# Four scaled transposed arrangements for the quaternion rotation, and attention scores in 64x64 tiles

## The edit

The rotation of sequences 2 to 8. With the features on the partitions, output group o is a sum of four terms, group (o + m) mod 4 scaled by one number per feature, each put where its output group stands. So the sequence is transposed in four arrangements (groups 0 1, 1 2, 2 3 and 3 0; the last is put together by GpSimd in `x30`), eight 128x128 transposes for `load` and eight for `rotate`. ScalarE writes the first arrangement to `xT`, scaled, and VectorE adds the other three, scaled, by one operation each for each half. `x1T` is no longer written for these sequences, and the fetch of the next one waits for `rotate`.

The scores. The 128 queries are taken in two halves, and each half is multiplied with the 192 keys that it can see (in the first window 64 or 128) instead of 256 (128): four products on 64 rows and 64 columns of TensorE instead of two on 64 rows and 128 columns. The keys of four windows are kept side by side (`kT`), and the order of previous and current keys is the same for all windows. The score banks are cleared once, since parts of them are now read by the mask without being written.

```diff
-                            for c in range(DC):
-                                o = bank(u + c, i)
+                            for m in range(2):
+                                o = bank(u + m, i)
                                 for k in range(NW):
-                                    mm = pe.transpose(o[:, k * P:(k + 1) * P], x1tok[:, k, c * P:(c + 1) * P],
+                                    mm = pe.transpose(o[:, k * P:(k + 1) * P], x1tok[:, k, m * K:m * K + P],
                                                       ident[:, :])
...
                         elif kind == "rotate":
-                            wait_taken(pe, st["load_use"] - 1, i)
-                            wait_taken(pe, st["load_use"], i)
-                            for co in range(DC):
-                                o = bank(u + co, i)
-                                for c in range(DC):
-                                    mm = pe.matmul(o[:, :], rot[:, c, co * P:(co + 1) * P], x1T[:, c, :],
-                                                   start=(c == 0), stop=(c == DC - 1))
+                            pe.wait_ge(wrapped, at(st["load"] - 1, i, LOADS))
+                            for m in range(2, 4):
+                                o = bank(u + m - 2, i)
+                                for k in range(NW):
+                                    in_ = x1tok[:, k, P:D] if m == 2 else x30[:, k, :, :].rearrange("p a d -> p (a d)")
+                                    mm = pe.transpose(o[:, k * P:(k + 1) * P], in_, ident[:, :])
                                 mm.then_inc(proj_full, 1)
...
-                            n = 2 * P if w else P
+                            k0 = (w - 1) * P if w else 0
                             for hh in range(2):
-                                for par in range(2):
-                                    head = head_of(2 * st["g"] + par, hh)
-                                    r = slice(DH * par, DH * par + DH)
-                                    mm = pe.matmul(sc[(g + par) % 4][:, hh, 0:n], qT[r, head // 2, :],
-                                                   kT[r, head // 2, :, :].rearrange("p a b -> p (a b)")[:, 0:n],
-                                                   start=True, stop=True)
-                                    if hh == 1:
-                                        mm.then_inc(s_full, 1)
+                                for half in range(2):
+                                    a0, a1 = (half * QH, half * QH + 3 * QH) if w else (0, (half + 1) * QH)
+                                    for par in range(2):
+                                        head = head_of(2 * st["g"] + par, hh)
+                                        r = slice(DH * par, DH * par + DH)
+                                        mm = pe.matmul(sc[(g + par) % 4][half * QH:(half + 1) * QH, hh, a0:a1],
+                                                       qT[r, head // 2, half * QH:(half + 1) * QH],
+                                                       kT[r, head // 2, :, :].rearrange("p a b -> p (a b)")[:, k0 + a0:k0 + a1],
+                                                       start=True, stop=True)
+                                        if hh == 1 and half == 1:
+                                            mm.then_inc(s_full, 1)
...
-                        if kind in ("load", "rotate"):
+                        if kind == "load":
+                            o = wait_full(a, u, i)
                             for c in range(DC):
-                                o = wait_full(a, u + c, i)
-                                dst = x1T[:, c, :] if kind == "load" else xT[s][:, c, 1:T + 1]
-                                a.copy(dst, o[:, :]).then_inc(taken(u + c, i), 1)
+                                ins = a.activation(xT[s][:, c, 1:T + 1], o[:, :], ACT.Copy, scale=rot_by[:, c, 0:1])
+                            ins.then_inc(taken(u, i), 1)
...
+                        elif kind == "load":
+                            n = st["load"]
+
+                            pool.wait_ge(mixed, at(n, i, LOADS, NW, NW))
+                            if st["rotate_use"] is not None:
+                                wait_full(pool, st["rotate_use"], i)
+                            pool.tensor_copy(x30[:, :, 0, :], x1tok[:, :, 3 * K:4 * K])
+                            pool.tensor_copy(x30[:, :, 1, :], x1tok[:, :, 0:K]).then_inc(wrapped, 1)
...
+                        elif kind in ("load", "rotate"):
+                            for m in range(1, 2) if kind == "load" else range(2, 4):
+                                n = u + m if kind == "load" else u + m - 2
+                                o = wait_full(v, n, i)
+
+                                wait_taken(v, n - 1, i)
+                                for c in range(DC):
+                                    x_ = xT[s][:, c, 1:T + 1]
+                                    ins = v.scalar_tensor_tensor(x_, o[:, :], rot_by[:, c, m:m + 1], x_, ALU.mult, ALU.add)
+                                ins.then_inc(taken(n, i), 1)
...
+                            if st["turn_use"] is not None:
+                                wait_full(v, st["turn_use"], i)
```

More of the change, by code:

```diff
@@ L42 @@
 MW = K + E
-N_MADE = 18
+N_MADE = 16
 L = 2
@@ L48 @@
 HID = D * 4 * 2 // 3
+QH = P // 2
 HJ = [P] * ((HID - P // 2) // P) + [(HID - P // 2) % P, P // 2]
@@ L152 @@
 VECTOR_LATER = {"down": -1, "fin": 6, "fin.0": 7, "fin.1": 5, "fin.2": 1, "fin.3": -3, "gate": 1, "gate.0":
-                -6, "gate.4": 0, "gate.5": 0, "gelu": -22, "hnorm": -3, "load": -3, "mean": -2, "norm.0": -3,
[1 row of a table added]
                 "norm.2": 2, "norm.3": -2, "out": -1, "pick": -1, "qkv": 3, "qkv.0": -1, "qkv.1": 0, "qkv.2":
[1 row of a table removed]
[1 row of a table added]
                 "score.1.1": 3, "score.2.0": -3, "score.2.1": 3, "score.3.0": 1, "square_sum.0": 1,
@@ L237, in number @@
         st["outs"] = c.take("outs", kind == "out" and st["wins"][-1] == NW - 1)
-        for what in ("qkv", "turn", "wo", "gate", "value", "load", "lead"):
+        for what in ("qkv", "turn", "wo", "gate", "value", "load", "rotate", "lead"):
             st[what + "_use"] = c.n.get("last_" + what)
@@ L308, in build @@
         ident_bf = sb("ident_bf", [P, P], BF16)
-        mask = sb("mask", [P, 2, 2 * P])
+        mask = sb("mask", [P, 2 * P])
         tabs = sb("tabs", [P, L, 4, NW, DH])
         rot = sb("rot", [P, DC, D])
+        rot_by = sb("rot_by", [P, DC, 4])
         wqkv = sb("wqkv", [P, L, DC, 3 * INNER])
@@ L578, in _ @@
                     pool.memset(below[:, :], 0.0).then_inc(made, 1)
-                    pool.memset(mask[:, :, :], 0.0).then_inc(made, 1)
+                    pool.memset(mask[:, :], 0.0).then_inc(made, 1)
                     pool.memset(earlier[:, :], 1.0).then_inc(made, 1)
@@ L587, in _ @@
                               ).then_inc(made, 1)
-                    pool.wait_ge(made, N_MADE - 7)
+                    pool.wait_ge(made, N_MADE - 5)
                     pool.affine_select(out=earlier[:, :], in_=earlier[:, :], compare_op=ALU.is_gt, fill=0.0,
@@ L596, in _ @@
                                        base=0, pattern=[[1, K]], channel_multiplier=-1).then_inc(made, 1)
-                    for par in range(2):
[L598 to L604, removed]
+                    cur, prev = mask[:, P:2 * P], mask[:, 0:P]
+                    pool.affine_select(out=cur, in_=cur, compare_op=ALU.is_ge, fill=MASKED, base=0,
+                                       pattern=[[-1, P]], channel_multiplier=1).then_inc(made, 1)
+                    pool.affine_select(out=prev, in_=prev, compare_op=ALU.is_ge, fill=MASKED, base=0,
+                                       pattern=[[1, P]], channel_multiplier=-1).then_inc(made, 1)
                     n = [0]
@@ L660, in _ @@
                         for c in range(DC):
+                            for m in range(4):
+                                pool.tensor_copy(rot_by[p0:p0 + K, c, m:m + 1],
+                                                 coef[p0:p0 + K, 2 * c + half, (m + half) % 4:(m + half) % 4 + 1])
                             for o in range(4):
@@ L1319, in build @@
             x1T = sb("x1T", [P, DC, T])
+            x30 = sb("x30", [P, NW, 2, K])
             raw = sb("qkraw", [P, 2, 2, INNER])
@@ L1329, in build @@
             qT = sb("qT", [P, IC, P])
-            kT = sb("kT", [P, IC, 2, P])
+            kT = sb("kT", [P, IC, NW, P])
             nm = sb("nm", [P, 4, 2])
@@ L1358, in build @@
             edge = sem("edge")
+            cleared = sem("cleared")
             summed = sem("summed")
@@ L1385, in build @@
             reloaded = sem("reloaded")
+            wrapped = sem("wrapped")
             picked = [sem(f"picked{w}") for w in range(NW)]
@@ L1460, in one @@
                             fetch(1)
-                        elif st["kind"] == "load" and st["load"] % 2 == 0:
-                            wait_full(sp, st["use"] + 1, i)
```

(14 more changed lines are left out.)

## The program it belongs to

```python
# rotation: the 256 features are 4 groups of 64 (w, x, y, z); the spectral gate is one
# number per feature, so the filter is a scaling
x_right = hamilton(x_filtered, q_right_conj)
x_rotated = hamilton(q_left_n, x_right)      # output group o = sum over m of coef[o, m] * group m
...
# local attention: windows of 128 tokens, 8 heads of 64, all in float32
sim = einsum('bhwid,bhwjd->bhwij', bq, bk)   # 128 queries; keys of this window and of the one before
mask = (i < j) | (i > j + WINDOW) | (j == -1)
attn = softmax(where(mask, -max, sim))
out = einsum('bhwij,bhwjd->bhwid', attn, bv)
```

## Baseline

| | |
|---|---|
| Time, median of 3 runs (range) | 1802.65 us (1801.23 to 1803.29) |
| Time of the profiled execution | 1800.33 us |
| Its span, first to last instruction | 1798.6 us |
| Mean granted TensorE clock | 0.961 of full speed |
| PE busy (share of the span) | 1660.5 us (92%) |
| DVE busy | 1064.6 us (59%) |
| ACT busy | 876.0 us (49%) |
| POOL busy | 166.6 us (9%) |
| Chain that ended last, by engine | PE 70%, DVE 6%, ACT 3%, issue 3% |

### Profiler output for the unedited kernel

One profiled execution on the slowest core, in us unless ns is written; L12 is line 12 of the kernel. 1 busy time (PEld: TensorE's weight loads), 2 busy tenths in 40 slices (PEclk: granted clock), 3 DMA queues, 4 the chain that ended last, 5 costly groups with the idle time before them and its releaser, 6 DMA issues.

```text
span 1798.6 us, 26075 instructions
## 1 busy us (share of the span) xinstructions
PE 1660.5 (92%) x8263; PEld 987.0 (55%) x8265; DVE 1064.6 (59%) x2981; ACT 876.0 (49%) x2129; POOL 166.6 (9%) x278
## 2 busy tenths in 40 slices
PE   5879997699999999999999999999999999999996
PEld 2568885455555555555555555555455555555565
DVE  7763332666665666566656665666665656565652
ACT  2213332456363646373736373737363737373731
POOL 5024432110100010000100010001000000000000
PEclk8759998899999999999999999999999999999998
DMA  8725443120100011101100111001001010000010
GB/s 239 277 62 145 126 126 95 48 63 17 33 29 7 19 63 28 46 12 32 29 13 15 61 32 48 13 28 32 13 15 57 13 36 13 13 13 13 13 36 12
DMA packets 97969, 89.12 MB, mean 50 GB/s; under 512 B 22772, under 2 KB 83784, under 8 KB 97720
## 3 DMA queue, kind: packets, MB, share of 16 engines
q1 hardware_dynamic: 89000, 75.82, 13.4%
q0 software_dynamic: 5344, 10.72, 2.4%
q10 hardware_dynamic: 3504, 1.06, 0.2%
HBM read 67.38 MB, written 20.19 MB: 49 GB/s over the span
## 4 chain that ended last, share of the span: by engine, by line
PE 70%; DVE 6%; ACT 3%; issue 3%; DMA 0%; POOL 0%; ACTq 0%; DVEq 0%; POOLq 0%
PE pj L1550 18%; PE pj L1630 17%; PE pj L1636 8%; PE pj L1608 6%; PE ob L1599 5%; PE sp L1584 4%; PE sp L1574 4%; PE pj L1558 3%; PE pj L1540 1%; DVE ssum L1819 1%; DVE xc L1882 1%; PE pj L1618 1%; PE pj L1614 1%; PE pj L1642 1%; ACT qksq L1687 1%
## 5 line engine op out<-in xcount | busy, mean ns | idle before, releaser
L1550 PE MATMUL pj<-wqkv,xT 128*128 128x512 f32 x768 | 343.6, 597 | 0.6 <-ACT xT L1672 0.6
L1630 PE MATMUL pj<-xsq,w 128*128 128x512 f32 (+3 forms) x748 | 321.0, 576 | 7.4 <-DVE hid L1902 4.5
L1711 ACT ACTIVATE prob<-prob,nm 128x256 f32<-128x256 f32 (+1 forms) x512 | 239.2, 468 | 73.5 <-DVE nm L1842 73.3
L1550 PEld LDWEIGHTS pj<-wqkv,xT 128*128 128x128 f32 x768 | 144.8, 192 | 170.8 <-issue 170.8
L1842 DVE CUSTOM_DVE_ANT_0 prob<-sp,mask 128x256 f32<-128x256 f32 (+1 forms) x512 | 167.9, 386 | 112.6 <-issue 112.6
L1630 PEld LDWEIGHTS pj<-xsq,w 128*128 128x128 f32 (+1 forms) x748 | 135.1, 189 | 144.5 <-issue 138.4
L1599 PE MATMUL ob<-pT,vv 128*64 128x128 f32 x1792 | 126.2, 289 | 35.2 <-DVE pT L1437 21.7
L1584 PEld LDWEIGHTS sp<-ident,prob 128*128 128x128 f32 x896 | 106.3, 141 | 94.4 <-issue 70.9
L1636 PE MATMUL pj<-hid,w 128*128 128x512 f32 (+3 forms) x340 | 142.0, 572 | 1.2 <-DVE hid L1902 1.2
L1599 PEld LDWEIGHTS ob<-pT,vv 128*64 128x64 f32 x1792 | 102.4, 143 | 71.0 <-DVE pT L1437 36.7
L1584 PE MATMUL sp<-ident,prob 128*128 128x128 f32 x896 | 125.5, 274 | 15.0 <-ACT prob L1711 15.0
(11 more groups left out here) (299 smaller groups left out, 2214.3 us busy)
## 6 DMA issues: line engine op xcount, KB each, us to landing
rb<-reciprocals SPq DMA_DIRECT2D x128, 128.0 KB, 3.0
w1x<-w_folded SPq DMA_DIRECT2D x72, 128.0 KB, 2.7
slots_y<-yt SPq DMA_DIRECT2D x36, 256.0 KB, 2.3
x1tok<-in_x_dram SPq DMA_DIRECT2D x10, 512.0 KB, 6.6
w1m<-in_L_ffn_w_dram SPq DMA_DIRECT2D x8, 512.0 KB, 7.0
w2m<-in_L_ffn_w_dram SPq DMA_DIRECT2D x8, 512.0 KB, 8.5
x_after_moe<-x1tok SPq DMA_DIRECT2D x8, 512.0 KB
x1out<-x_after_moe SPq DMA_DIRECT2D x8, 512.0 KB, 3.3
```

Source lines behind the costliest of these rows:

```text
L1550: mm = pe.matmul(o[:, :], xs(s, c, w * P, P), wqkv[:, l, c, k * INNER:(k + 1) * INNER], start=(c == 0), stop=(c == DC - 1))
L1630: mm = pe.matmul(o[0:P if j == NJ - 1 else HJ[j], 0:tn], cols, h[:, c, t0:t1], start=(c == 0), stop=(c == DC - 1))
L1711: ins = a.activation(prob[:, g % 4, hh, 0:n], prob[:, g % 4, hh, 0:n], ACT.Exp, bias=nm[:, g % 4, hh:hh + 1], scale=-1.0, accum_out=rs[:, ...
```

## Measured

New time over old: 1.0061, so slower.

The changed kernel takes 1811.98 us (median of 5 runs, 1810.11 to 1813.27); the kernel before takes 1801.23 us beside it. The ratio is 1.0061, with a 95% interval of 1.0045 to 1.0077: 10.75 us slower. The span of the profiled execution grew from 1798.6 to 1808.3 us, 9.7 us.

The account below looks back on a forecast made before the run. It took TensorE, busy 92% of the span, as the bound. Scores +31 and +17 us and rotation -4 us gave +44 us, halved to +22 us: 1825 us, 1780 to 1852 in 8 of 10 cases, with 0.60 for slower.

Parts of the forecast that it names:

- sum of +44 us: Whole kernel: +31 us and +17 us for the score products, -4 us net for the rotation, before halving.
- the rotation with -4 us: Rotation of seven sequences: 18 us less TensorE work against 14 us of new wait, net -4 us.
- The scores, forecast at +31 and +17 us: Score products on TensorE: eight instructions take 672 ns instead of 512, +31 us in 192 groups; first windows +17 us.
- The first windows' floor of 70 ns an instruction: First windows' scores: 256 instructions of 73 ns become 512 of at least about 70 ns, +17 us.
- strongest way to the other side: All four 64x64 score tiles stream at once, about 390 ns a group, -23 us; rotation gives 10 us: 1770 us; faster 0.34.
- The rotation's work: Eight transposes replace the dense products, 2.5 us less TensorE a sequence; six VectorE additions cost 4.5 us, 31 us in all.
- The rotation's new wait: VectorE's additions between a window's score mask and the next sequence's first projection: 2 us of wait a sequence, 14 us.
- The halving of the sum: Whole kernel: +44 us halved to +22 us for what waits absorb and better overlap than in strict order.

## Afterwards

### Why the prediction missed

The direction was right by luck, and the size was too large: it forecast 22 us slower, half of a sum of +44 us, and 10.75 us were measured. Both parts of the sum had the wrong sign: the scores stood in it with +48 us, the rotation with -4 us. **The main cause of the outcome is the rotation: alone it made the kernel 19.1 us slower (1821.08 against 1801.98 us), although it saves TensorE 17.1 us of work, while the scores alone made it 8.75 us faster (1793.23 us).** In the trace of the kernel with the rotation alone, 16.0 us of delay lie at the seven rotations.

- *The scores, forecast at +31 and +17 us.* This step failed. It took two instructions at a time as the limit, because each float32 product is two instructions in a row on the same tile, and so priced a 192-column instruction at 84 ns and the eight for two heads at 672 ns. The trace shows 1536 of them busy for 75.9 us, 49 ns each and 395 ns for eight: by an estimate more than three of these tiles work at once, since alone such an instruction would take 168 ns at the rate of the 512-column ones. The first windows' floor of 70 ns an instruction fell too: their 512 instructions take 17.7 us, 35 ns each, where 256 took 18.6 us before. All score products together fell from 116.9 to 93.6 us. The Trainium skill's page "TensorEngine Tiling (Array Packing)", section "Key Properties", says that "Tiles operate independently"; the 49 ns agree. The prediction had this, with 390 ns a group, -23 us and level first windows, in its strongest way to the other side, and left it out of its sum.
- *What a shorter score stage is worth.* That waits take part of it was foreseen only for a growth, and put at one half. They take more of the saving: with the scores alone, 14.8 of 23.4 us turn into waits of the feed-forward products for VectorE's sum and ScalarE's copies. That these do not come earlier because the scores did is how the waits read; no run tested it.
- *The rotation's work, forecast at 2.5 us less on TensorE and 31 us more on VectorE.* Both sizes held: the product took TensorE 25.9 us and the transposes in its place 8.8 us, 2.4 us less a sequence, and VectorE's additions take 29.6 us (705 ns each).
- *The rotation's new wait, forecast at 2 us a sequence, 14 us in all.* This step failed in its size; the place was right. In six sequences TensorE stands idle for 1.61 us in front of the transposes of the probabilities and 1.80 us in front of the projection, 3.4 us; in the first of the seven it is 5.80 us, as the additions stand ahead of a norm product there: 26.3 us in all, more than the 17.1 us of work that was saved. With the additions cut to one column the wait in front of the projection was gone and the kernel took 1786.84 us.
- *What the wait costs beyond itself.* This term was left out. In the wait the granted clock fell from 1.00 to 0.50 in four of the six sequences, and the projection behind it took 6.91 to 7.08 us instead of the 5.39 us of the other two. With TensorE kept busy through the same waits by products that nobody reads, the clock stayed at 1.00 in all six, those four got 1.5 to 1.7 us each back, 6.6 us together, and the kernel took 1802.91 us, where the whole change took 1811.98 us. The Trainium skill's page "TensorE: Matmul & The Clock Gate", section "Part 1: The HAM clock gate", has the clock follow how busy the engine has been recently; the run with TensorE kept busy agrees, with 5.39 us for each of the six projections. The clock fell behind the 5.80 us wait too; what that cost was not measured by itself.
- *The halving of the sum.* The errors of the two parts were of opposite sign, and halving what was left brought the forecast nearer; that is luck, and no reading of the profile. With the scores alone and the rotation alone as measured, the sum is -8.75 + 19.1 = +10.4 us.

### What to carry to other kernels

Work that leaves the busiest engine is only worth its time if what replaces it is ready when that engine comes back: here 2.4 us of TensorE's work per sequence became 4.2 us of VectorE's, in the chain that the next projection waits for. Where the new work stands in the other engine's list counts as well: in the changed kernel VectorE's additions have no shift of their own in `VECTOR_LATER`, they run ahead of masks and once ahead of a norm product that TensorE waits for, and no run tried another place for them. Price a new gap on TensorE as the gap and the slower clock after it, and look in the granted clock of the stretch behind it. And price small tiles by a row in which as many of them are in flight as the change will have; where there is none, keep both prices and widen the range.

### What was not expected of the hardware

- Four 64x64 float32 tiles share TensorE well: 49 ns an instruction of 192 columns, where two 64x128 tiles took 128 ns for 256 columns; per column 0.26 and 0.50 ns.
- The same gap does not always bring the clock down. Waits of 1.61 and 1.80 us left it at 1.00 after the transposes at 649 and 1011 us and halved it after four others of one execution. Elsewhere it differs between kernels that wait alike: after waits of 0.90 and 1.45 us the kernel before shows 0.65 and 0.50 at 930 to 934 us, and the kernel with the scores alone 1.00 at the same place in its work, which moves one window by 1.2 to 1.3 us either way.
